# A row recurrence with two attentions and two expert layers: the second copy of hid on GpSimd, idle matmuls in the recurrence, and both attentions in another order

## The chip, the cores and the metric

The program runs on the 8 cores of one Trainium2 chip. Each core takes 2 of the 16 images; they exchange nothing. The time is the device time in microseconds (us) of the slowest core. Three runs of the kernel before took 161.95 to 162.82 us, median 162.61.

## The reference, cut to what matters

```python
x = conv_lstm(x)              # x (16, 96, 16, 16); below, row by row
x = x + mix(group_norm(x))    # 32 groups; x @ Ah along rows, then @ Av along columns
t = tokens(x)                 # 256 tokens of 96 an image
for attention, experts in ((attn_2, ffn_2), (attn_3, ffn_3)):
    t = t + attention(layer_norm(t))   # 6 heads of 16, causal softmax, projection
    t = t + experts(layer_norm(t))     # 4 experts of 384, the top 2 kept, exact gelu

# conv_lstm: for each of 16 image rows (h, c: (batch, 48, 16))
s = conv1x3(h, w_s2s) + conv1x3(row, w_i2s * mask)   # 192 gate channels
o, f, i, g = split(sigmoid(s), 4)
c = f * c + i * g
h = o * tanh(c)
x = x + conv1x1(all_h, w_skip * mask) + b_skip       # behind the last row

# Ah, Av: product of 16 reflections each
A = A - 2 / sum(v * v) * outer(A @ v, v)             # for each row v of Vv, Vh
```

## The kernel before

The kernel is written with one instruction list for each engine, in the order of the code, and semaphores between the engines (`x.then_inc(name, 1)`, `engine.wait_ge(name, n)`). Nothing is scheduled behind the author's back: an engine works through its list, and a wait holds all that stands behind it. Most helpers run an instruction or two, so a line of the profile is a line of a helper, and the order is seen only where the helpers are called.

**The recurrence.** The 16 rows form a ring through the engines. For row r TensorE holds the gate sums in two banks, G and F in one, I and O in the other. `input_gates(r)` (L531, L533) adds the products of the image row, one row ahead of their use; `hidden_gates(r)` (L547, L550) adds those of the previous hidden row and waits for both copies of it. ScalarE then takes the sigmoids (L358, L362, L364). VectorE multiplies (L1059) and updates the cell by a scan (L1062). ScalarE takes the tangent (L366). VectorE writes output gate times tangent into `hid` twice: L1074 into partitions 0 to 47 (semaphore `hid_first`), L1076 into partitions 64 to 111, one column further left (`hid_done`), so that one matmul over 112 partitions sees two taps of the convolution. With that the next row's `hidden_gates` begins.

Other work is put into the gaps of the ring by hand: on VectorE the reflections (`refl...`, L957, L962) and the splitting of weights into high and low parts, in the function that the loop calls between the gates and the copies; on TensorE the skip convolution of rows that are done, transposes and the mixing matrices; on GpSimd the preparation of the reflection vectors (L293 to L299). `keep_warm(bank, products)` (L514) issues matmuls of 512 columns on a tile of zeros, `idle`; nothing reads their results.

**The normalisation.** Group means by matmul, the two mixes (L577), transposes to tokens, layer norm.

**The attentions.** For image b = 0 and 1: the tokens, split in a high and a low part, are projected to queries and keys (L665, L669), rounded (ScalarE) and split (VectorE, L1140). `scores` (L695) gives each query's maximum, which VectorE reduces (`reduce_scores`). `transpose_shift` brings the maxima to TensorE's side, ScalarE copies them (`copy_shift`), and `shifted_scores` (L731 to L747) computes the scores again with the maximum subtracted, for ScalarE's exponentials (`exp`, L431). `weighted_values` (L756) multiplies with the values (`project_v`, `copy_v`). `copy_pv` copies the result, `transpose_pv` (L766) turns it, VectorE divides (`normalise_heads`), `transpose_heads` (L772) turns it back, `copy_heads`, and `project_heads` (L778) projects. VectorE adds it to the tokens and normalises them for the experts. The first attention stands by itself; the second one's image 0 is laced into the first layer's last experts.

**The experts.** For each image and expert two matmul layers with gelu between them; TensorE is busy nearly throughout.

## Time and profile before

The profile is of one execution; its numbers are per core. The stages are read from core 4:

| what | us |
|---|---|
| median of 3 runs (lowest, highest) | 162.61 (161.95, 162.82) |
| the profiled execution's own time; its span | 162.41; 160.6 |
| TensorE, VectorE, ScalarE, GpSimd busy in the span | 142.1, 93.3, 83.2, 20.0 |
| core 4: start | 0 to 5.0 |
| recurrence | 5.0 to 43.6 |
| normalisation and first tokens | 43.6 to 52.2 |
| first attention | 52.2 to 79.4 |
| first experts | 79.4 to 110.1 |
| second attention | 110.1 to 131.7 |
| second experts and the output | 131.7 to 160 |

TensorE is busy for 88% of the span, but in the recurrence and the attentions much of this is short matmuls one after another while a chain goes through other engines; a high share there doesn't mean that TensorE sets the time. The granted clock stands as 1.00 for full speed (2.4 GHz) and 0.50 for half (1.2 GHz). For cores 4 and 7 the view prints 1.00 over the recurrence, for core 2 0.50, although the same matmuls take the same time on all three: the durations are the surer witness.

### The profile page before, as it was taken

The page shows a single profiled execution, that of the slowest core. Times are in us where ns is not written, and L with a number is a line of the kernel's source. Part 1 is how long each engine was busy: PE and PEld are TensorE (multiplying, and loading weights), DVE is VectorE, ACT ScalarE, POOL GpSimd, SP SyncE. Part 2 cuts the span into 40 slices and gives each one's busy share as a digit, 9 for nine tenths or more (in the row PEclk, how much of TensorE's full clock was granted, in tenths as well). Part 3 has the DMA queues.
Part 4 walks back from the last instruction along what each step waited for, and adds up shares of the span by engine and source line. Part 5 has one row for each costly group of instructions (what it writes and reads, how often), then busy time and mean ns, then how long its engine had stood idle before and what let it go on. Part 6 is the DMA issues. An engine that isn't in the chain of part 4 may idle for free.

```text
span 160.6 us, 3693 instructions; the slowest of 8 cores (158.3 to 160.6 us)
## 1 busy us (share of the span) xinstructions
PE 142.1 (88%) x1435; PEld 120.3 (75%) x1435; DVE 93.3 (58%) x365; ACT 83.2 (52%) x225; POOL 20.0 (12%) x40
## 2 busy tenths in 40 slices
PE   6657769999793999979999999989999999999992
PEld 4557657988561888756689998978577768999991
DVE  2468777777858399512118858668247341863621
ACT  3234466565581565648045645636761674465541
POOL 7820000000013000000140132000100014013000
PEclk9999999999999699995699999999999999999999
DMA  5999920000000000000000000000000000000001
GB/s 148 210 343 274 342 83 2 4 0 4 0 0 2 0 4 0 0 4 0 0 0 4 0 0 2 4 0 0 2 4 0 0 0 4 0 0 4 0 0 49
DMA packets 1376, 5.99 MB, mean 37 GB/s; under 512 B 176, under 2 KB 400, under 8 KB 1104
## 3 DMA queue, kind: packets, MB, share of 16 engines
q1 hardware_dynamic: 1200, 5.54, 11.4%
q10 hardware_dynamic: 160, 0.23, 0.4%
q8 instruction: 11, 0.18, 0.4%
q14 instruction: 5, 0.04, 0.1%
HBM read 5.57 MB, written 0.20 MB: 36 GB/s over the span
## 4 chain that ended last, share of the span: by engine, by line
PE 67%; DVE 19%; ACT 5%; issue 4%; DMA 2%; DVEq 0%
PE psum L821 11%; PE psum L514 6%; PE psum L802 4%; PE psum L756 4%; PE psum L806 3%; PE psum L803 3%; PE psum L547 3%; DVE i_cell L1062 3%; DMA lstm_w<-in_lstm 2%; PE psum L665 2%; PE psum L747 2%; PE psum L669 2%; PE psum L731 2%; PE psum L740 2%; ACT cell_tanh L366 2%
## 5 line engine op out<-in xcount | busy, mean ns | idle before, releaser
L448 ACT ACTIVATE act_h<-psum,ffn_w 128x256 f32<-128x256 f32 x48 | 22.5, 474 | 18.8 <-PE psum L806 18.8
L821 PE MATMUL psum<-ffn_w,act_h 128*128 128x96 f32 x192 | 27.9, 271 | 0.0
L821 PEld LDWEIGHTS psum<-ffn_w,act_h 128*128 128x128 f32 x192 | 25.0, 191 | 0.1
L802 PE MATMUL psum<-xh,w_high 128*128 128x256 f32 x48 | 17.3, 361 | 0.2
L514 PE MATMUL psum<-idle 128*128 128x512 f32 x39 | 15.8, 530 | 1.5 <-DVE idle L942 1.5
L547 PE MATMUL psum<-hid,lstm_w 112*48 112x32 f32 x120 | 10.4, 270 | 7.1 <-DVE hid L1076 7.0
L547 PEld LDWEIGHTS psum<-hid,lstm_w 112*48 112x48 f32 x120 | 8.6, 184 | 9.7 <-DVE hid L1074 8.4
L310 POOL TENSOR_TENSOR ln_rstd<-ln_var,half_neg 128x2 f32<-128x2 f32 x8 | 5.6, 703 | 70.5 <-DVE ln_var L1124 70.4
L806 PE MATMUL psum<-xl,w_high 128*128 128x256 f32 x48 | 13.8, 288 | 0.0
L416 ACT ACTIVATE neg_high<-psum,const 112x256 fp32r<-112x256 f32 x24 | 9.9, 473 | 7.0 <-PE psum L669 6.9
L803 PE MATMUL psum<-xh,w_low 128*128 128x256 f32 x48 | 13.5, 280 | 0.0
L1147 DVE TENSOR_REDUCE blk_max<-psum 128x6 f32<-128x768 f32 x12 | 11.4, 955 | 3.3 <-PE psum L704 3.1
L431 ACT ACTIVATE probs_T<-psum 128x384 f32<-128x384 f32 x24 | 10.2, 493 | 5.0 <-PE psum L747 5.0
L514 PEld LDWEIGHTS psum<-idle 128*128 128x128 f32 x39 | 8.8, 246 | 3.9 <-DVE idle L942 1.5
L531 PE MATMUL psum<-image,lstm_w 96*48 96x32 f32 x128 | 11.1, 268 | 0.6 <-DVE lstm_w L949 0.6
L1140 DVE TENSOR_TENSOR qk_split<-psum,neg_high 112x512 fp32r<-112x512 f32 x12 | 8.3, 688 | 5.1 <-ACT neg_high L416 5.0
L533 PE MATMUL psum<-image,lstm_w 96*48 96x30 f32 x128 | 11.1, 266 | 0.0
L1226 DVE SCALAR_TENSOR_TENSOR tok<-psum,gate,tok 128x96 f32<-128x96 f32 x28 | 7.6, 312 | 5.7 <-PE psum L821 5.4
L531 PEld LDWEIGHTS psum<-image,lstm_w 96*48 96x48 f32 x128 | 9.7, 194 | 1.3 <-DVE lstm_w L949 1.3
L550 PE MATMUL psum<-hid,lstm_w 112*48 112x32 f32 x120 | 10.5, 268 | 0.0
L802 PEld LDWEIGHTS psum<-xh,w_high 128*128 128x128 f32 x48 | 9.2, 191 | 1.5 <-issue 1.4
L358 ACT ACTIVATE zero_gf<-psum 112x32 f32<-112x32 f32 x16 | 3.2, 199 | 13.3 <-PE psum L550 10.9
(177 smaller groups left out, 330.6 us busy)
## 6 DMA issues: line engine op xcount, KB each, us to landing
ffn_w<-in_ffn SPq DMA_DIRECT2D x2, 1544.0 KB, 16.7
att_w<-in_att SPq DMA_DIRECT2D x2, 432.0 KB, 12.3
const<-in_const SPq DMA_DIRECT2D x1, 761.5 KB, 7.8
lstm_w<-in_lstm SPq DMA_DIRECT2D x1, 252.4 KB, 5.8
lstm_w<-in_lstm SPq DMA_DIRECT2D x1, 252.0 KB, 3.8
image<-in_x ACTq DMA_DIRECT2D x1, 192.0 KB, 4.0
out<-out_sb SPq DMA_DIRECT2D x2, 96.0 KB, 1.7
vecs<-in_vecs ACTq DMA_DIRECT2D x1, 34.0 KB, 5.6
```

The lines of the kernel that those rows point to most:

```text
L431: nc.scalar.activation(probs_T[:, b, h, :], own_bank(b, SCORES[h // 2][h % 2])[:, 0:3 * HALF], ACT.Exp, scale=QK_SCALE[l]).then_inc(exp_do ...
L448: nc.scalar.activation(act_h[:, b, i % 3, :], own_bank(b, HIDDEN[i % 2])[:, 0:T], ACT.Gelu, bias=part(ffn_w[l], FFN_AT, "b1")[:, i:i + 1]) ...
L514: mm(bank[at][:, 0:n], idle[:, 0:HALF], idle[:, 0:n], start=True, stop=True)
L531: mm(gate_out(r, q), wi[:, 1, q, :], x, start=True, stop=False, skip_group_check=True)
L533: last = mm(gate_out(r, q)[:, :, 1:W], wi[:, 0, q, :], x[:, :, 0:W - 1], start=False, stop=False, skip_group_check=True)
L547: mm(gate_out(r, q), ws[:, 1, q, :], hid[:, r, :, 2:W + 2], start=False, stop=False, skip_group_check=True)
L550: last = mm(gate_out(r, q), ws[:, 0, q, :], hid[:, r, :, 0:W], start=False, stop=True, skip_group_check=True)
L802: mm(out, w1_high[l][:, w], xh[:, cols], start=True, stop=False)
L803: mm(out, w1_low[l][:, w], xh[:, cols], start=False, stop=False)
L806: mm(out, w1_high[l][:, w], xl[:, cols], start=False, stop=True).then_inc(h_mm[b], 1)
L821: last = mm(out[:, t, :], act_h[:, b, i % 3, t * HALF:(t + 1) * HALF], part(ffn_w[l], FFN_AT, "w2")[:, i * C:(i + 1) * C], start=False, st ...
L1147: nc.vector.tensor_reduce(blk_max[:, b, 2 * j:2 * j + 2, :], pair, AX.X, ALU.max).then_inc(s_max[b], 1)
```

## The change

Five things are done at once.

1. The second copy of `hid` (before L1076 on VectorE) is written by GpSimd, from the same two inputs, for rows 0 to 14. GpSimd's four instructions on the reflection vectors are laced between its first copies. ScalarE waits for `hid_done` of the row before ahead of each output gate, since GpSimd now reads that tile.
2. The idle tile is set in two halves, so that two idle matmuls of 256 columns can start after the first half; eleven of 512 follow (before: two and four of 512). Each of the first two input blocks has three idle matmuls behind it, rows 1 to 9 have four behind theirs, rows 10 to 15 three, and ten (before: three) stand around the mixing and six before the first token transposes.
3. First attention: on TensorE the shifted scores, the value projection of image 1, `transpose_heads` and `project_heads` change places; on ScalarE `copy_pv` stands first; on VectorE `normalise_heads` stands before the last maximum.
4. Second attention: three idle matmuls between the scores go, `transpose_heads` and `project_heads` stand earlier; before it, behind the last expert's scores, six idle matmuls become three and the token transposes of image 1 move ahead of the last one; ScalarE rounds those tokens after its fourth exponential.
5. VectorE: the ranks of the gates are split from the weights, with the token split between them; the third query split stands before the first maximum.

```diff
             reflections = vecs[:, 0:H * W].rearrange("p (j w) -> p j w", j=H)
...
+            pool.wait_ge(hid_zeroed, HID_ZEROS)
+            pool.wait_ge(vals_set, 1)
+            for r in range(H - 1):
+                pool.wait_ge(o_done, r + 1)
+                pool.wait_ge(tanh_done, r + 1)
+                nc.gpsimd.tensor_tensor(hid[G1:GM, r + 1, :, 0:W], out_gate[G1:GM, :].rearrange("m (b w) -> m b w", b=B),
+                                        cell_tanh[G1:GM, :].rearrange("m (b w) -> m b w", b=B), ALU.mult).then_inc(hid_done, 1)
...
                 act.wait_ge(o_mm, r + 1)
+                if r:
+                    act.wait_ge(hid_done, r)
                 nc.scalar.activation(out_gate[G1:GM, :], bank[io_bank(r)][G1:GM, 0:BW], ACT.Sigmoid).then_inc(o_done, 1)
...
             for r in range(2):
-                keep_warm(gf_bank(r), 1)
-            keep_warm(7, 4)
+                keep_warm(gf_bank(r), 1, T)
+            pe.wait_ge(idle_set, 2)
+            keep_warm(7, 11)
             pe.wait_ge(masked_w, 1)
             pe.wait_ge(x_loaded, 16)
             input_gates(0)
+            keep_warm(7, 3)
             input_gates(1)
+            keep_warm(7, 3)
...
+                if r < 10:
+                    keep_warm(7, 4)
+                elif r < 15:
+                    keep_warm(5, 3)
+                else:
+                    keep_warm(gf_bank(14), 3)
             skip(len(SKIP_ROWS) - 1)
-            keep_warm(2, 1)
+            keep_warm(2, 2)
             pe.wait_ge(skip_add, len(SKIP_ROWS))
             transpose_image(1)
-
+            keep_warm(3, 2)
...
             mix(1, 0)
+            keep_warm(3, 1)
...
             mix(1, 1)
-            keep_warm(3, 2)
+            keep_warm(3, 5)
...
+            keep_warm(3, 6)
             transpose_tokens(0, 0)
...
                     shifted_scores(l, 1, 0)
+                    transpose_heads(l, 0)
                     shifted_scores(l, 1, 1)
-                    transpose_heads(l, 0)
+                    project_heads(l, 0)
                     shifted_scores(l, 1, 2)
-                    project_heads(l, 0)
                 else:
...
                     weighted_values(l, 0, 0)
+                    scores(l, 1, 0)
                     weighted_values(l, 0, 1)
-                    scores(l, 1, 0)
-                    keep_warm(HIDDEN[0], 3)
                     scores(l, 1, 1)
...
                     shifted_scores(l + 1, 0, 1)
-                    keep_warm(NBANKS + HIDDEN[1], 3)
+                    keep_warm(NBANKS + HIDDEN[1], 2)
                     shifted_scores(l + 1, 0, 2)
-                    keep_warm(NBANKS + HIDDEN[1], 3)
                     transpose_tokens(2 * l + 2, 1)
+                    keep_warm(NBANKS + HIDDEN[1], 1)
...
                 tt(hid[0:FEAT, r + 1, :, 1:W + 1], o, c_tanh, ALU.mult).then_inc(hid_first, 1)
-                if r + 1 < H:
-                    tt(hid[G1:GM, r + 1, :, 0:W], o, c_tanh, ALU.mult).then_inc(hid_done, 1)
...
                 if l + 1 < LAYERS:
                     split_qk(l + 1, 0, 1)
+                    split_qk(l + 1, 0, 2)
                     reduce_scores(l + 1, 0, 0)
-                    split_qk(l + 1, 0, 2)
```

GpSimd, from its last memset to the group norm, before (the reflection vectors; `vecs` are the loaded vectors):

```order
L289 MEMSET vals 128x24
L293 ISA
L293 TENSOR_TENSOR refl_square<-vecs 32x256
L294 COPY refl<-vecs 32x16
L296 TENSOR_SCALAR refl_coef<-refl_coef 32x16
L299 TENSOR_TENSOR refl_vecs<-vecs,refl_coef 32x256
L304 TENSOR_TENSOR gn_rstd<-gn_var,half_neg 96x2
```

The same place now:

```order
L289 MEMSET vals 128x24
L297 ISA
L297 TENSOR_TENSOR hid<-out_gate,cell_tanh 48x2x16
L301 TENSOR_TENSOR refl_square<-vecs 32x256
L297 TENSOR_TENSOR hid<-out_gate,cell_tanh 48x2x16
L303 COPY refl<-vecs 32x16
L305 TENSOR_SCALAR refl_coef<-refl_coef 32x16
L297 TENSOR_TENSOR hid<-out_gate,cell_tanh 48x2x16
L309 TENSOR_TENSOR refl_vecs<-vecs,refl_coef 32x256
L297 TENSOR_TENSOR hid<-out_gate,cell_tanh 48x2x16 x12
```

The four instructions of the reflections now stand one by one behind the copies of rows 0, 1 and 2.

TensorE, one plain row of the recurrence, before (gates from the hidden row, then those from the next image row; two images each):

```order
L547 MATMUL psum<-hid,lstm_w 48x32 x2
L550 MATMUL psum<-hid,lstm_w 48x32 x2
L547 MATMUL psum<-hid,lstm_w 48x32 x2
L550 MATMUL psum<-hid,lstm_w 48x32 x2
L531 MATMUL psum<-image,lstm_w 48x32 x2
L533 MATMUL psum<-image,lstm_w 48x2x15 x2
L531 MATMUL psum<-image,lstm_w 48x32 x2
L533 MATMUL psum<-image,lstm_w 48x2x15 x2
```

And now:

```order
L560 MATMUL psum<-hid,lstm_w 48x32 x2
L563 MATMUL psum<-hid,lstm_w 48x32 x2
L560 MATMUL psum<-hid,lstm_w 48x32 x2
L563 MATMUL psum<-hid,lstm_w 48x32 x2
L544 MATMUL psum<-image,lstm_w 48x32 x2
L546 MATMUL psum<-image,lstm_w 48x2x15 x2
L544 MATMUL psum<-image,lstm_w 48x32 x2
L546 MATMUL psum<-image,lstm_w 48x2x15 x2
L527 MATMUL psum<-idle 128x512 x4
```

Four idle matmuls stand behind the row's gates, ahead of the wait for the next hidden row.

TensorE, end of the first attention, before (`const,heads` is the transpose of the heads, `att_w,heads_T` their projection, `probs_T,vals` the weighted values of image 1):

```order
L772 MATMUL psum<-const,heads 96x128 x2
L731 MATMUL psum<-qk_split 128x256 x2
L733 MATMUL psum<-qk_split 128x128 x2
L740 MATMUL psum<-mask_t,mask_a 128x2x64 x4
L747 MATMUL psum<-shift_T,neg_sel 128x384 x2
L778 MATMUL psum<-att_w,heads_T 128x96 x2
L756 MATMUL psum<-probs_T,vals 32x256 x3
```

And now:

```order
L795 MATMUL psum<-const,heads 96x128 x2
L754 MATMUL psum<-qk_split 128x256 x2
L756 MATMUL psum<-qk_split 128x128 x2
L763 MATMUL psum<-mask_t,mask_a 128x2x64 x4
L770 MATMUL psum<-shift_T,neg_sel 128x384 x2
L801 MATMUL psum<-att_w,heads_T 128x96 x2
L754 MATMUL psum<-qk_split 128x256 x2
L756 MATMUL psum<-qk_split 128x128 x2
L763 MATMUL psum<-mask_t,mask_a 128x2x64 x4
L770 MATMUL psum<-shift_T,neg_sel 128x384 x2
L779 MATMUL psum<-probs_T,vals 32x256 x3
```

A whole group of shifted scores (L754 to L770) that stood ahead of the projection now stands behind it, and ahead of the weighted values.

## Rows read from the trace of the kernel before

**Rows 1.** Busy us by stretch, core 2: PE, PEld, DVE, ACT, POOL, clock, DMA, GB/s.

```profile
5.00:7.30 2.30, 1.02 (x37) 0.94 (x39) 1.07 (x5) 0.78 (x4) 1.99 (x7) 1.00 0.98 266
8.40:56.00 47.60, 38.10 (x498) 31.71 (x499) 34.51 (x161) 25.17 (x93) 3.02 (x5) 0.50 0.26 84
```

**Rows 2.** Timeline, one row, core 7: start, us, engine, line, op, [idle before <-releaser].

```profile
23.71 0.38 PE L547 MATMUL psum<-hid,lstm_w 112*48 112x32 f32 x4 [0.73 <-DVE hid L1076]
...
24.80 0.28 DVE L1062 TENSOR_TENSOR_SCAN i_cell<-zero_gf,i_kept 48x64 f32<-48x64 f32 x1
24.82 0.38 PE L533 MATMUL psum<-image,lstm_w 96*48 96x30 f32 x4
...
25.38 0.19 DVE L1074 TENSOR_TENSOR hid<-out_gate,cell_tanh 48x32 f32<-48x32 f32 x1
...
25.60 0.19 DVE L1076 TENSOR_TENSOR hid<-out_gate,cell_tanh 48x32 f32<-48x32 f32 x1
...
25.94 0.37 PE L547 MATMUL psum<-hid,lstm_w 112*48 112x32 f32 x4
```

**Rows 3.** Timeline, core 2, the gates of row 1.

```profile
7.19 0.28 PE L547 MATMUL psum<-hid,lstm_w 112*48 112x32 f32 x4 [1.24 <-DVE hid L1076]
...
7.81 0.29 PE L533 MATMUL psum<-image,lstm_w 96*48 96x30 f32 x4
...
8.12 0.28 DVE L1062 TENSOR_TENSOR_SCAN i_cell<-zero_gf,i_kept 48x64 f32<-48x64 f32 x1
```

**Rows 4.** Timeline, core 7, start of TensorE.

```profile
1.46 2.93 PE L514 MATMUL psum<-idle 128*128 128x512 f32 x6 [1.46 <-DVE idle L942]
...
5.00 0.38 PE L531 MATMUL psum<-image,lstm_w 96*48 96x32 f32 x4 [0.62 <-DVE lstm_w L949]
```

**Rows 5.** Timeline, core 4, the idle matmuls of the second attention.

```profile
129.03 1.89 PE L514 MATMUL psum<-idle 128*128 128x512 f32 x7
```

**Rows 6.** Timeline, core 7, GpSimd beside VectorE.

```profile
10.20 0.25 POOL L296 TENSOR_SCALAR refl_coef<-refl_coef 32x16 f32<-32x16 f32 x1 [2.39 <-DVE refl_coef L1018]
...
10.54 0.61 POOL L299 TENSOR_TENSOR refl_vecs<-vecs,refl_coef 32x256 f32<-32x256 f32 x1
...
10.64 0.66 DVE L1062 TENSOR_TENSOR_SCAN i_cell<-zero_gf,i_kept 48x64 f32<-48x64 f32 x1
```

**Rows 7.** Timeline, core 7, one of the mixes.

```profile
45.16 1.17 PE L577 MATMUL psum<-spatial,image_T 128*96 128x256 f32 x2
```

**Rows 8.** Timeline, core 4, projections and first scores, both layers.

```profile
53.48 0.53 PE L665 MATMUL psum<-xh,qkv_high 128*112 128x256 f32 x1
...
57.56 0.47 PE L695 MATMUL psum<-qk_split 48*128 48x128 f32 x2
...
115.60 0.37 PE L665 MATMUL psum<-xh,qkv_high 128*112 128x256 f32 x1 [0.47 <-ACT xh L407]
...
118.13 1.50 PE L756 MATMUL psum<-probs_T,vals 128*32 128x256 f32 x24
```

**Rows 9.** Timeline, core 4, the first attention's second half.

```profile
71.56 0.55 PE L766 MATMUL psum<-const,pv_sb 96*128 96x96 f32 x4 [1.06 <-ACT pv_sb L436]
...
73.99 0.39 PE L731 MATMUL psum<-qk_split 48*128 48x256 f32 x2
...
74.92 0.69 PE L778 MATMUL psum<-att_w,heads_T 97*128 97x96 f32 x4
...
78.37 0.43 PE L654 MATMUL psum<-const,ln_x 128*96 128x128 f32 x2 [0.17 <-DVE ln_x L1129]
```

**Rows 10.** Timeline, core 4, the second attention.

```profile
99.38 0.37 PE L669 MATMUL psum<-xl,qkv_high 128*112 128x256 f32 x1 [0.34 <-DVE xl L1135]
...
106.24 0.33 PE L695 MATMUL psum<-qk_split 48*128 48x128 f32 x2 [0.68 <-DVE qk_split L1140]
...
113.95 0.96 PE L514 MATMUL psum<-idle 128*128 128x512 f32 x3
...
120.16 0.96 PE L514 MATMUL psum<-idle 128*128 128x512 f32 x3
```

More of the change, by code:

```diff
@@ L940, in _ @@
                                  nc.vector.tensor_scalar)
-            nc.vector.memset(idle[:].bitcast(F32), 0.0).then_inc(idle_set, 1)
+            for columns in (slice(0, T), slice(T, 2 * T)):
+                nc.vector.memset(idle[:, columns].bitcast(F32), 0.0).then_inc(idle_set, 1)
             dve.wait_ge(hid_zeroed, 1)
@@ L1200, in shares, with ranks @@
                     step(tt(same, other, own, ALU.is_equal))
-                def weights():
+                def ranks():
                     step(tt(same, same, tri.unsqueeze(1).to_broadcast(cube), ALU.mult))
@@ L1205, in weights @@
                     step(nc.vector.tensor_reduce(rank, more, AX.X, ALU.add))
+                def weights():
                     step(stt(kept, rank, 1.5, prob, ALU.is_lt, ALU.mult))
@@ L1210, in weights @@
                     tt(gate[:, tiles, :], kept, total.unsqueeze(2).to_broadcast(wide), ALU.mult).then_inc(gate_done[b], 1)
-                return differences, shares, weights
+                return differences, shares, ranks, weights
             gate_scalar = gate[:].unsqueeze(3)
@@ L1248, in _ @@
                 first = 2 * l
-                differences, shares, weights = zip(*(gate_steps(l, b) for b in range(B)))
+                differences, shares, ranks, weights = zip(*(gate_steps(l, b) for b in range(B)))
                 if l == 0:
@@ L1265, in _ @@
                         split_qk(l, 1, j)
-                    for j in range(NJ):
-                        reduce_scores(l, 1, j)
+                    reduce_scores(l, 1, 0)
+                    reduce_scores(l, 1, 1)
+                    normalise_heads(l, 0)
+                    reduce_scores(l, 1, 2)
                     make_shift(l, 1)
-                    normalise_heads(l, 0)
                 add_attention(l, 0)
@@ L1276, in _ @@
                 shares[0]()
+                ranks[0]()
                 weights[0]()
@@ L1297, in _ @@
                     norm_apply(first + 2, 0)
-                weights[1]()
+                ranks[1]()
                 if l + 1 < LAYERS:
                     split_tokens(first + 2, 0)
+                weights[1]()
                 add_expert(l, 1, 0)
```

42 lines of the change are left out of this document (23 added, 19 removed).

## The prediction

> **What bounds the kernel now.** I read the granted clock by stretch first, then the timeline of one row of the recurrence, then the waits in the two attentions; the two expert stages only to see that TensorE is busy there throughout. No single engine bounds the kernel: the recurrence is a ring TensorE, ScalarE, VectorE, TensorE with a full stop per row, the attentions are chains with TensorE in them, and the experts are TensorE's own length.
>
> The clock. On core 2 the record gives TensorE its upper level, 2.4 GHz, around 5 us and the lower, 1.2 GHz, from 8 us to 56 us [rows 1]. On core 7 the view prints full speed for the same time, but its matmuls contradict it: the four that open a row take 0.38 us there [rows 2], against 0.28 on core 2 in its early stretch [rows 3]. I take core 7's and core 4's recurrence for the lower level, and the first projections too (below). What stood before the rise on core 2 was the six idle matmuls; on core 7 the same six raised nothing. Core 2 fell back once only the small gate matmuls were left.
>
> The ring of one row at the lower level: gates begin at 23.71, the scan at 24.80, the first copy of hid at 25.38, the second at 25.60, and the next row's gates at 25.94, 2.23 us after the last [rows 2]. At the upper level the scan comes 0.93 after the gates instead of 1.09 [rows 3]: a row is worth 0.16. VectorE's own work after the gates (the multiply before the scan) is what holds it there, so doubling the clock gives no more.
>
> **The change, part by part.** The sum is against the profiled execution, 162.41 us (span 160.6), which lies 0.2 below the median of the runs, 162.61.
>
> Idle matmuls at the start. Before, six of them take 2.93 us from 1.46 on, and the first gates start at 5.00, when the masked weights are there [rows 4]. Now the work of twelve stands ahead of the gates and starts some 0.2 earlier, as the memset that they wait for is cut in two. At 2.93/6 = 0.49 each they last to about 7.1, at the upper level's 1.89/7 = 0.27 [rows 5] to 4.5. With the clock rising on the way I take 6.0, 1.0 late. Then two gate blocks with three idle matmuls behind each: at the upper level a block takes from 7.19 to the end of its last matmul at 8.10, 0.91 [rows 3], so 2 x (0.91 + 3 x 0.27) = 3.4 before row 1's gates, where the ring needed 2.2 (from 5.00 on core 7 to 7.19 on core 2, which start alike [rows 3, 4]). Less drains that overlap, 0.6 to 1.2 late. Cost taken: 1.6; ends 0.3 and 3.2.
>
> Rows 1 to 15. At the upper level a row's TensorE work is 0.91 plus 4 x 0.27, 2.0, just under a ring of 2.07: the idle matmuls fit. In the rows with a skip, a transpose or the selections it is some 0.1 to 0.3 over; I count 0.4 in all. Fourteen steps at 0.16 give 2.2. In the six or so rows where the work that the program puts beside the gates on VectorE is last, what counts instead is that the second copy leaves VectorE, 0.22 (25.38 to 25.60 [rows 2]); together 2.5. One row loses: GpSimd's product for the reflection vectors, 0.61 [rows 6], moves behind its third copy, and VectorE's next dot waits for it; against that goes the stall that it causes now, a scan of 0.66 instead of 0.28 [rows 2, 6]. I take 0.3. Rows: 2.5 - 0.4 - 0.3 = 1.8 gained; ends 0.5 and 3.
>
> The copy on GpSimd. No row shows a 48 x 32 product there. From above it is 0.61, for eight times the elements; from below 0.19, VectorE's; nearest is its small operation of 0.25 [rows 2, 6]. If it starts soon after VectorE's first, at 25.45, and takes 0.26, it is done at 25.71 where VectorE's second is done at 25.79: 0.08 a row, 1.2 in fifteen. But if it cannot read beside VectorE's first copy it starts at 25.57 and ends at 25.83, some 0.05 late, 0.75 in fifteen. The row for that is the same scan: it starts 0.10 after GpSimd's product and takes 0.38 too long, so the two do keep each other out [rows 6]. I take nothing; ends 1.2 gained and 3.75 lost (below). The new wait of ScalarE for hid_done before the output gate is free: TensorE waited for the same copy before that row's gates, and behind it queue only the tangent and copies of that row.
> The Trainium skill says, in SBUF — State Buffer, section Who interferes with whom, that a VectorE instruction with two SBUF inputs contends with a GpSimd instruction that reads SBUF, the second one to issue being blocked. Both copies are of that kind, so by the page the copy is the late one, 0.75 us worse in the sum than what I take; the 0.66 us scan agrees.
>
> The normalisation of the image. Two mixes of 1.17 us at the lower level [rows 7] stand one behind the other on the path; at the upper one each should be about half a microsecond shorter. Ten idle matmuls, three before, stand around them now, in front of matmuls that may be ready: 2 in front of the second transpose, 2 before the group means, 5 before the tokens. At 0.27 I give back 0.5 of 1.0. Gain 0.5; ends -0.5 and 1.0. Six more before the token transposes lie in the wait for the layer norm and cost nothing as long as they are quick (1.6).
>
> The first projections. Eighteen matmuls from 53.48 to 57.56 at the lower level, 4.08; the same eighteen in the second layer, at the upper, from 115.60 to 118.13, 2.53 [rows 8]. Gain 1.55, end 0.8, if ScalarE's rounding becomes the slower of the two.
>
> First attention. TensorE idles 1.06 before the transposes of the weighted values, until ScalarE has copied them [rows 9]; the copy now comes first on ScalarE, and the value projection that stood ahead moves behind. And the output projection, at 74.92, goes ahead of the last shifted scores, which begin at 73.99: 0.93 [rows 9]. What ends the stage, the token transpose at 78.37, waits for the layer norm behind that projection (0.17 idle, VectorE) [rows 9], so both count: 2.0. Next in line are the seven idle matmuls before that transpose, 1.89 [rows 5], issued behind the first weighted values: about as late, so 2.0 is also the cap. Ends 1.0 and 2.2.
>
> Second attention. The low part of the tokens ahead of the gate weights takes TensorE's 0.34, the third split ahead of the first maximum the 0.68 [rows 10]: 1.0. Three idle matmuls before the token transposes (0.96) and three between the scores (0.96) leave the path [rows 10]: 1.9. Sum 2.9; ends 1.5 and 3.3. The splitting of the ranks from the weights on VectorE only lets the tokens in between; the first expert's addition comes some 0.7 later, and TensorE does not wait for it before the third expert.
>
> Sum: 162.41 + 1.6 - 1.8 - 0 - 0.5 - 1.55 - 2.0 - 2.9 = 155.3 us.
>
> **Rivals.** First, slower: the clock stays at the lower level through the recurrence. A row's own gates last there until 25.20, 1.49 after 23.71 [rows 2], and four idle matmuls at 0.43 to 0.49 make 3.2 to 3.4 against a ring of 2.23: each row is then TensorE's, 1.0 longer in nine rows, and with three idle matmuls 0.6 longer in five. That is 12 more, with the start 14; the attention orders give back 4.9: 171 us. It decides within the first two rows. For it: six idle matmuls raised the clock on core 2 and not on core 7. Against: eleven long ones without a pause are twice that, and it fell only where nothing but small matmuls was left.
> Second: the two engines keep each other out in both directions. The copy waits for VectorE's first (0.05), and VectorE's next product then waits for the copy; at the 0.25 of a small GpSimd operation a row [rows 6] this is 3.75 over fifteen rows, 159 us. The scan of 0.66 speaks for it; that VectorE has time to spare in plain rows, against. This is the case that the page's rule above points to.
> Third: the orders change nothing, because ScalarE's exponentials or VectorE's maxima are last there anyway: 155.3 + 4.9 = 160.2. For it: what TensorE's waits end on there is ScalarE's or VectorE's work each time [rows 9, 10]. Against: that work itself starts earlier by these orders.
> Fourth: the copy gains its 1.2 and the start loses 0.5 only: 153.
>
> **How the numbers follow.** The forecast has 0.56, the first rival 0.05, the second 0.11, the third 0.12, the fourth 0.14; 0.02 is for no change at all. The likeliest case alone is 153.5 to 157.5; to hold eight in ten the range takes in the fourth with its copy at best, and most of the second and third: 151.5 to 160.5. Half a per cent, 0.8 us, is about what can be told from no change. All cases but the first and the last lie below 161.8: faster 0.92, same 0.02, slower 0.06.
>
> **What would show it.** The granted clock at 2.4 GHz from before 8 us on, on every core; gates to scan 0.93; a plain row near 2.05; the first gates near 6, row 1's near 9; the copy on GpSimd of 0.25 to 0.3, ending about where VectorE's second ended; the last copy of hid at about the same time as now; the eighteen projections in 2.5; no idle microsecond before the transposes of the weighted values; the seven idle matmuls last before the token transposes. Wrong would be gates that wait behind idle matmuls in plain rows, a granted clock of 0.5 in the recurrence, or an attention whose exponentials begin no earlier after its projections than before.

## The result, and the profile after

The changed kernel takes 153.38 us (median of 4 runs), the kernel before 162.72 on the same chip; the ratio is 0.943, 95% interval [0.939, 0.947]. The profiled execution of the changed kernel took 153.24, its span is 151.4. Each kernel is compared with the kernel before on its own chip; medians are of all runs, ratios and the words faster and slower of undisturbed ones, in which neither a die nor a single core fell behind.

Busy time and the chain that ended last, on the page of the changed kernel:

```profile
PE 142.3 (94%) x1509; PEld 117.8 (78%) x1509; DVE 90.1 (60%) x351; ACT 82.3 (54%) x225; POOL 24.0 (16%) x55
...
PE 85%; DVE 6%; ACT 3%; issue 2%; POOL 2%; DVEq 0%; POOLq 0%
PE psum L527 17%; PE psum L844 13%; PE psum L825 5%; PE psum L779 4%; PE psum L829 4%; PE psum L826 4%; PE psum L560 3%; PE psum L754 2%; PE psum L688 2%; PE psum L692 2%; PE psum L770 2%; PE psum L718 2%; PE psum L544 2%; PE psum L763 2%; PE psum L689 2%
```

TensorE is as long busy as before (142.1), but the span is shorter by 9. The idle matmuls (L527) now head the chain with 17%. That doesn't make them cost 17% of the time: they stand on the path where TensorE reaches its wait at about the moment at which the wait ends.

Where the time went is read best stage by stage, since in most stages the cores of an execution, and two executions, agree within 0.05 us. The table is from the timeline of core 4, in us. The two middle columns are experiments told below: the orders of the attentions alone, and these with the idle matmuls but both copies on VectorE.

| stage, from and to | before | orders | orders, idle matmuls | changed |
|---|---|---|---|---|
| start to the gates of row 1 | 7.68 | 7.81 | 8.22 | 9.45 |
| to the end of the last copy of hid | 35.91 | 35.91 | 34.22 | 33.72 |
| to the first token transposes | 8.66 | 8.66 | 7.23 | 7.23 |
| to the first projections | 1.23 | 1.22 | 0.99 | 0.98 |
| to the first exponential | 11.81 | 11.69 | 10.29 | 10.29 |
| to the first experts | 14.07 | 12.13 | 12.15 | 12.13 |
| to the second layer's first projections | 19.21 | 19.23 | 19.22 | 19.22 |
| to the second experts | 33.12 | 30.25 | 30.26 | 30.24 |
| to the last instruction | 25.83 | 25.83 | 25.83 | 25.83 |

The first stage is the one in which the cores differ. Over the eight cores the gates of row 1 begin at 6.94 to 8.56 us before, 7.17 to 8.53 with the orders, 8.22 to 9.66 with the idle matmuls and 8.33 to 9.61 in the changed kernel: the 1.23 between the last two columns is chance on core 4, not the copy.

The start of the changed kernel on core 4, where [rows 4] show the one before on core 7 (start, length, engine and line, operation):

```profile
1.19 5.49 PE L527 MATMUL psum<-idle 128*128 128x256 f32 x13 [1.19 <-DVE idle L966]
6.61 0.36 PE L544 MATMUL psum<-image,lstm_w 96*48 96x32 f32 x4
...
9.45 0.28 PE L560 MATMUL psum<-hid,lstm_w 112*48 112x32 f32 x4
```

The thirteen idle matmuls take 5.49 here and 4.33 on core 5: the sooner the clock is up, the shorter they are. That it is up by the gates of row 1 is seen in their 0.28, the time of core 2's early stretch [rows 3], where core 7 took 0.38 [rows 2].

One plain row, core 4, to be held against [rows 2]:

```profile
20.82 0.28 PE L560 MATMUL psum<-hid,lstm_w 112*48 112x32 f32 x4
...
21.66 1.20 PE L527 MATMUL psum<-idle 128*128 128x512 f32 x4
21.75 0.29 DVE L1086 TENSOR_TENSOR_SCAN i_cell<-zero_gf,i_kept 48x64 f32<-48x64 f32 x1
...
22.33 0.19 DVE L1098 TENSOR_TENSOR hid<-out_gate,cell_tanh 48x32 f32<-48x32 f32 x1
22.44 0.25 POOL L297 TENSOR_TENSOR hid<-out_gate,cell_tanh 48x32 f32<-48x32 f32 x1 [1.76 <-ACT cell_tanh L378]
...
22.83 0.28 PE L560 MATMUL psum<-hid,lstm_w 112*48 112x32 f32 x4
```

The row takes 2.01 us for 2.23. From the gates to the scan it is 0.93 for 1.09. GpSimd's copy begins 0.11 behind VectorE's and ends at 22.69, 0.36 behind VectorE's start; before, the second copy ended 0.41 behind it.

Not every row is plain. The last one, same core:

```profile
40.18 0.19 DVE L1098 TENSOR_TENSOR hid<-out_gate,cell_tanh 48x32 f32<-48x32 f32 x1 [0.29 <-ACT cell_tanh L378]
40.40 0.69 DVE L1006 TENSOR_TENSOR w_low<-ffn_w,w_high 128x512 fp32r<-128x512 f32 x1
40.64 0.57 POOL L297 TENSOR_TENSOR hid<-out_gate,cell_tanh 48x32 f32<-48x32 f32 x1 [2.69 <-ACT cell_tanh L378]
...
41.35 0.28 PE L560 MATMUL psum<-hid,lstm_w 112*48 112x32 f32 x4 [1.26 <-POOL hid L297]
```

Here the copy starts 0.46 behind VectorE's and takes 0.57, and TensorE waits for it. Twelve kernels were run to take the change apart and to follow such places up.

### The profile page after: what moved, and what is told of

Its sections match the earlier page's. It is cut to its first block, busy times and chain, and to the rows that moved or that the text cites. A ratio compares the mean times of both kernels' runs of the same rounds, so it can differ in the third digit from the quotient of the medians.

```text
span 151.4 us, 3874 instructions; the slowest of 8 cores (150.2 to 151.4 us)
## 1 busy us (share of the span) xinstructions
PE 142.3 (94%) x1509; PEld 117.8 (78%) x1509; DVE 90.1 (60%) x351; ACT 82.3 (54%) x225; POOL 24.0 (16%) x55
## 4 chain that ended last, share of the span: by engine, by line
PE 85%; DVE 6%; ACT 3%; issue 2%; POOL 2%; DVEq 0%; POOLq 0%
PE psum L527 17%; PE psum L844 13%; PE psum L825 5%; PE psum L779 4%; PE psum L829 4%; PE psum L826 4%; PE psum L560 3%; PE psum L754 2%; PE psum L688 2%; PE psum L692 2%; PE psum L770 2%; PE psum L718 2%; PE psum L544 2%; PE psum L763 2%; PE psum L689 2%
## 5 line engine op out<-in xcount | busy, mean ns | idle before, releaser
L527 PE MATMUL psum<-idle 128*128 128x512 f32 (+1 forms) x113 | 36.5, 445 | 1.2 <-DVE idle L966 1.2
L527 PEld LDWEIGHTS psum<-idle 128*128 128x128 f32 x113 | 20.7, 204 | 5.0 <-DVE idle L966 1.2
L560 PEld LDWEIGHTS psum<-hid,lstm_w 112*48 112x48 f32 x120 | 5.5, 123 | 8.1 <-DVE hid L1098 6.6
L326 POOL TENSOR_TENSOR g_exp<-euler,g_diff 128x8 f32<-128x8 f32 x4 | 6.5, 1636 | 19.3 <-DVE g_diff L1213 19.3
L829 PEld LDWEIGHTS psum<-xl,w_high 128*128 128x128 f32 x48 | 9.0, 188 | 0.3
L826 PEld LDWEIGHTS psum<-xh,w_low 128*128 128x128 f32 x48 | 9.2, 191 | 0.0
L560 PE MATMUL psum<-hid,lstm_w 112*48 112x32 f32 x120 | 6.9, 212 | 2.3 <-POOL hid L297 2.3
L297 POOL TENSOR_TENSOR hid<-out_gate,cell_tanh 48x32 f32<-48x32 f32 x15 | 4.1, 273 | 28.0 <-ACT cell_tanh L378 28.0
## 6 DMA issues: line engine op xcount, KB each, us to landing
ffn_w<-in_ffn SPq DMA_DIRECT2D x2, 1544.0 KB, 16.4
```

The costliest lines, as they stand in the source:

```text
L527: mm(bank[at][:, 0:n], idle[:, 0:HALF], idle[:, 0:n], start=True, stop=True)
L560: mm(gate_out(r, q), ws[:, 1, q, :], hid[:, r, :, 2:W + 2], start=False, stop=False, skip_group_check=True)
L826: mm(out, w1_low[l][:, w], xh[:, cols], start=False, stop=False)
L829: mm(out, w1_high[l][:, w], xl[:, cols], start=False, stop=True).then_inc(h_mm[b], 1)
```

## The experiments

**The orders alone, and the idle matmuls without the copy.** The first kernel is the one before with parts 3 to 5 of the change as the diff has them; the second, whose edit stands here, is the changed kernel with the second copy back on VectorE and GpSimd's list as it was. Together with both kernels they split the change into three steps.

```diff
-            for r in range(H - 1):
-                pool.wait_ge(o_done, r + 1)
...
                 tt(hid[0:FEAT, r + 1, :, 1:W + 1], o, c_tanh, ALU.mult).then_inc(hid_first, 1)
+                if r + 1 < H:
+                    tt(hid[G1:GM, r + 1, :, 0:W], o, c_tanh, ALU.mult).then_inc(hid_done, 1)
```

> The kernel before with the orders of both attentions alone: no idle matmuls added in the recurrence and the normalisation, both copies on VectorE. Theory: the orders are worth 1.9 in the first attention and 2.9 in the second, whatever the clock was in the recurrence: 162.7 - 4.8 = 157.9 us. Rival: half of the first attention's gain comes from a clock that is up by then: 159 us. The difference from this kernel to the one with VectorE's copy is then what the idle matmuls are worth: about 4 by theory.

> The changed kernel with the second copy of hid back on VectorE, GpSimd's reflections in their old place, and ScalarE's added wait gone. Theory (the copy on GpSimd is worth little): a plain row goes from 2.02 to 2.07, and rows with long work on VectorE lose up to 0.22, together about 1.3 slower; against that the step after the third row gets shorter by about 0.3 (GpSimd's 0.6 us product is out of VectorE's way) and the fifteenth by about 0.6 (GpSimd's late copy there is gone): 153.4 to 154.2 us. Rival (the copy carries the gain of the recurrence): 0.2 a row, 156 us. Rival (the copy costs, as the two engines keep each other out): 152.5 us.

Measured: orders alone 157.24, ratio 0.966 [0.959, 0.974]; with the idle matmuls 154.14, ratio 0.947 [0.938, 0.955]. The orders give 1.9 and 2.9 in the table, in the two attentions and nowhere else, and these stages are as long with the recurrence at either clock. The idle matmuls then give 1.7 in the rows, 1.4 in the normalisation and 1.6 from the token transposes to the first exponential, and cost 0.4 at the start on this core, 0.4 to 2.5 on the eight. The copy gives 0.5, all in the rows. The theories held in their sums, and the rival that the copy carries the recurrence falls; but two parts of the copy's theory missed and made up for each other, 0.64 for 0.3 at the third step and 0.12 for 0.6 at the last. From the orders to the idle matmuls the whole kernel gains 3.1 where about 4 were expected.

Scan to scan, rows 0 to 15, core 4, with both copies on VectorE and then in the changed kernel:

```
2.69 2.07 2.45 2.43 2.24 2.07 2.07 2.06 2.24 2.43 2.10 2.56 2.32 2.82 2.55
2.68 2.02 3.09 2.22 2.02 2.01 2.02 2.02 2.17 2.21 2.17 2.55 2.12 2.59 2.67
```

A plain row gains 0.05. Five rows in which VectorE's own work is late gain 0.20 to 0.23. The third step loses 0.64 and the last 0.12. Of the 0.64 only part is new: in the kernel before that step took 2.81, with the scan held beside GpSimd's product as in [rows 6] (0.65 on core 4). With the idle matmuls and both copies on VectorE the scan begins 0.10 ahead of the product, and both keep their usual lengths:

```profile
11.23 0.28 DVE L1074 TENSOR_TENSOR_SCAN i_cell<-zero_gf,i_kept 48x64 f32<-48x64 f32 x1
11.33 0.61 POOL L299 TENSOR_TENSOR refl_vecs<-vecs,refl_coef 32x256 f32<-32x256 f32 x1
```

So 0.36 of the idle matmuls' 1.7 is this stall, gone by a shift in time.

**The copy alone,** on the kernel before.

```diff
-                if r + 1 < H:
-                    tt(hid[G1:GM, r + 1, :, 0:W], o, c_tanh, ALU.mult).then_inc(hid_done, 1)
```

> The kernel before with the second copy on GpSimd (and its reflections between the copies, and ScalarE's wait) alone. Theory: the copy's gain does not hang on the clock: plain rows go from 2.23 to 2.18, the step to the fourth scan from 2.81 to about 3.1, the last from 2.55 to about 2.7, the recurrence from 35.9 to 35.4 us between the second row's gates and the last copy, and the kernel is 0.3 to 0.6 faster: about 162.1. Rival: at the lower clock TensorE's own matmuls fill the gap: 35.9, no change.

Measured: 161.27 in one run, beside a median of 162.37. Plain rows go from 2.23 to 2.18, the third step is 3.08, the last 2.84. Between the gates of row 1 and the last copy that leaves 35.78 for 35.91, less than the 35.4 expected: the last step was put at 2.7, and the rows that select and transpose are held by TensorE at the lower clock (the eleventh step is 2.38 for 2.22). The rest is not in the rows: the normalisation falls from 8.66 to 8.30. GpSimd's power and VectorE's next step there, before:

```profile
50.44 1.55 POOL L310 TENSOR_TENSOR ln_rstd<-ln_var,half_neg 128x2 f32<-128x2 f32 x2 [2.54 <-DVE ln_var L1124]
51.63 0.57 DVE L1129 TENSOR_SCALAR ln_x<-tok,ln_mv,ln_rstd 128x96 f32<-128x96 f32 x2 [0.45 <-POOL ln_rstd L310]
```

With the copy on GpSimd, and nothing else changed:

```profile
50.13 1.52 POOL L320 TENSOR_TENSOR ln_rstd<-ln_var,half_neg 128x2 f32<-128x2 f32 x2 [2.53 <-DVE ln_var L1134]
50.95 0.57 DVE L1139 TENSOR_SCALAR ln_x<-tok,ln_mv,ln_rstd 128x96 f32<-128x96 f32 x2
```

VectorE starts 1.19 after the first power before, 0.82 with the change: 0.37, as much as the scan lost beside GpSimd's product [rows 6]. GpSimd's second power and VectorE's step become ready at about the same time; before, VectorE was held, in the other kernels it wasn't. What decides between them is not shown: the wait also goes in the kernel with idle matmuls and no copy, where the normalisation takes 7.23.

**No idle matmuls in the rows, and half of them.** The start, the normalisation and the rest stay as changed.

```diff
                 if r < 10:
-                    keep_warm(7, 4)
+                    keep_warm(7, 2)
                 elif r < 15:
-                    keep_warm(5, 3)
+                    keep_warm(5, 2)
```

> The changed kernel without the idle matmuls of rows 1 to 15; those at the start, around the mixes and before the tokens stay. Theory: small gate matmuls alone don't hold the clock, so it falls back to 1.2 GHz within the recurrence on every core; a plain row goes from 2.02 us to about 2.18 (0.16 a row, the difference that core 2 showed before), some 2 us over thirteen rows, the first mix and the projections lose another 1 to 2.5, and the rows in which TensorE was late behind idle matmuls give back 0.5: 156 to 157.5 us. Rival: the long train at the start is enough, the clock stays, and only the 0.5 comes back: about 153.

> The changed kernel with two idle matmuls behind each of the rows 1 to 14, for four (rows 1 to 9) and three. [...] Rival: two are enough, the clock stays at 2.4 GHz on all cores, plain rows take 2.02 as before, and the rows late behind idle matmuls give back 0.3 to 0.6: 152.8 to 153.1.

Measured: without them 157.75 and 157.84, ratio 0.970 [0.958, 0.981]; their cores' mean granted clock is 0.88, where the changed kernel's is near 1.00. The theory (156 to 157.5) has the direction and falls a little short; the rival (153) falls. The only trace is of an execution of 236.93 us, which shows nothing of these two, so the place of the fall is not seen. With half of them 163.64, ratio 1.007 [1.003, 1.011]: 0.3 to 1.1% slower than the kernel before. Busy time and clock by stretch of the half, core 5 and then core 4 (columns as in [rows 1]):

```profile
core 5: us, PE busy (x) PEld busy (x) DVE busy (x) ACT busy (x) POOL busy (x), PEclk, DMA share, GB/s
8.00:15.00 7.00, 6.10 (x123) 4.28 (x121) 3.16 (x17) 2.29 (x12) 2.40 (x7) 1.00 0.98 302
18.00:51.00 33.00, 33.00 (x387) 24.92 (x385) 18.81 (x85) 15.07 (x56) 3.09 (x11) 0.50 0.10 32
```

```profile
core 4: us, PE busy (x) PEld busy (x) DVE busy (x) ACT busy (x) POOL busy (x), PEclk, DMA share, GB/s
8.00:15.00 7.00, 5.27 (x105) 3.54 (x103) 3.49 (x19) 2.17 (x12) 2.03 (x6) 1.00 1.00 303
18.00:51.00 33.00, 27.83 (x427) 20.18 (x427) 25.18 (x113) 19.78 (x75) 5.00 (x13) 1.00 0.10 35
```

The same program, and in this execution the clock is back at 1.2 GHz by 18 us on seven of eight cores, on one it stayed (that core's span is 150.0, the others' 159.9 to 161.8); in the other nine it stayed on none to three. On core 5 TensorE is then busy without a gap, 33.00 of 33.00: at the lower clock gates and two idle matmuls are longer than the ring, and a plain row takes 2.57 for the 2.23 of the kernel before [rows 2], the later ones 2.8 to 3.7. So half the idle matmuls is worse than none: they no longer hold the clock, and they still take TensorE's time. The rival (two are enough) falls on seven cores.

**A shorter train at the start:** eight long idle matmuls for eleven.

```diff
-            keep_warm(7, 11)
+            keep_warm(7, 8)
```

> The changed kernel with eight instead of eleven long idle matmuls ahead of the first gates. In its trace the long idle matmuls follow each other in 0.43 us until the clock is up, between 4.0 and 7 us on the eight cores, and on the slowest cores the first gates start at 6.6, 1.4 later than before. Theory: the idle matmuls behind the gates finish raising the clock on the late cores, the first gates start up to 1.2 us earlier there, and the kernel is 0.5 to 1.2 faster: 152.2 to 152.9. Rival: on the late cores the clock doesn't rise, their rows are then set by TensorE's gates and idle matmuls at half clock, some 1 us a row: 165 us or more.

Measured: 158.85, between 154.03 and 174.18; in each of three of the four runs a single core is 4.6 us or more behind the other seven. One such core in the profiled execution, core 4:

```profile
15.28 2.08 PE L527 MATMUL psum<-idle 128*128 128x512 f32 x4
15.54 0.19 DVE L1098 TENSOR_TENSOR hid<-out_gate,cell_tanh 48x32 f32<-48x32 f32 x1 [0.29 <-ACT cell_tanh L378]
15.66 0.25 POOL L297 TENSOR_TENSOR hid<-out_gate,cell_tanh 48x32 f32<-48x32 f32 x1 [2.31 <-ACT cell_tanh L378]
17.29 0.38 PE L560 MATMUL psum<-hid,lstm_w 112*48 112x32 f32 x4
```

The copies are done by 15.91, the gates start at 17.29, behind four idle matmuls at the lower clock: 2.08 for the 1.20 of a plain row above. Its rows take 3.43 us each, up to 24 us; then the clock rises and they take 2.02. The experiment's rival is shown on this core, and with it the mechanism of the prediction's first rival, a row set by TensorE, near the 3.2 to 3.4 worked out there. The fourth run, without such a core, is no faster than the changed kernel either (154.03 for the 152.2 to 152.9 expected). With eleven long idle matmuls and those of the rows, one run of 32 has a single core so late (160.21, in the kernel with both copies on VectorE; no trace): the three matmuls make it rare, and whether they exclude it is not shown.

**Three idle matmuls less behind the second input block.**

```diff
             input_gates(1)
-            keep_warm(7, 3)
```

> The changed kernel without the three idle matmuls behind the second block of input gates. In its trace the gates of the second row start 1.19 us after the tangent of the first, against 0.54 in a plain row. Theory: TensorE is late there by its idle matmuls: 0.65 shorter, 152.7 to 152.8 us. Rival: the clock then rises late or falls, as the three are needed on the late cores: 154 us or more.

Measured: 152.82, ratio 0.942 [0.934, 0.949]. The first step goes from 2.68 to 2.04 on core 4, and the clock is up on every core. The theory held, 0.64 for 0.65 in that step.

**GpSimd's product ahead of its third copy.**

```diff
-                if r == 2:
                     pool.wait_ge(refl_step, 4)
                     pool.wait_ge(refl_start, 1)
                     nc.gpsimd.tensor_tensor(refl_vecs[:], reflections, ...
```

> The changed kernel with GpSimd's product for the reflection vectors issued straight behind the scaling of its coefficients, ahead of the third copy of hid instead of behind it. In the changed kernel VectorE's next dot waits for that product until 1.12 us after the tangent, and the step from the third scan to the fourth is 3.09 us; with the copy on VectorE, and the product where it was before, it was 2.45. Theory (VectorE's wait is all of it): that step comes to 2.2 to 2.5, the one before it may grow by up to 0.4 (the product then stands beside the scan of that row, which took 0.66 instead of 0.28 before): 0.3 to 0.8 shorter, 152.6 to 153.1 us. Rival (the product only moves the stall one row up, and GpSimd's third copy comes late behind it): no gain, 153.4 or more.

Measured: 153.04, ratio 0.942 [0.936, 0.948]. The third step goes from 3.09 to 2.58, a little outside the 2.2 to 2.5 expected, and the others stay. Core 4:

```profile
11.09 0.61 POOL L308 TENSOR_TENSOR refl_vecs<-vecs,refl_coef 32x256 f32<-32x256 f32 x1
11.20 0.65 DVE L1085 TENSOR_TENSOR_SCAN i_cell<-zero_gf,i_kept 48x64 f32<-48x64 f32 x1
...
12.25 0.25 POOL L297 TENSOR_TENSOR hid<-out_gate,cell_tanh 48x32 f32<-48x32 f32 x1 [0.55 <-ACT cell_tanh L377]
12.36 0.17 DVE L980 SCALAR_TENSOR_TENSOR refl_prod<-refl,vecs 32x16 f32<-32x16 f32 x1
```

VectorE's dot (L980) no longer waits, but the scan beside the product is 0.65 long instead of 0.28, as in [rows 6]: of 0.88 (3.09 to the 2.21 of such a row) 0.37 comes back as that stall.

**VectorE's split moved out of the last row.**

```diff
-                if r == 15:
-                    low_part(0, 1, 2)
-                    split_b2(1)
...
                     make_shift(l, 1)
+                    low_part(0, 1, 2)
+                    split_b2(1)
                     normalise_heads(l, 0)
```

> The changed kernel with VectorE's split of weights and of the second bias (0.69 and 0.60 us) moved from behind the fifteenth hid copy into the first attention, where VectorE waits. In the changed kernel GpSimd's fifteenth copy starts 0.48 us after the tangent and takes 0.57, where the other fourteen start after 0.14 and take 0.25. Theory A: VectorE's split keeps GpSimd out; then the copy is as quick as the others and the row 0.6 shorter: 152.7 us. Theory B: GpSimd comes late by itself (0.48), and only the long run of it is VectorE's: 0.3 shorter, 153.1 us. Theory C: neither: no change, 153.4.

Measured: 153.16, ratio 0.942 [0.933, 0.951]. GpSimd's last copy, core 4:

```profile
40.47 0.19 DVE L1095 TENSOR_TENSOR hid<-out_gate,cell_tanh 48x32 f32<-48x32 f32 x1 [0.29 <-ACT cell_tanh L378]
40.92 0.25 POOL L297 TENSOR_TENSOR hid<-out_gate,cell_tanh 48x32 f32<-48x32 f32 x1 [2.69 <-ACT cell_tanh L378]
```

It takes 0.25 again, but it still starts 0.45 behind VectorE's copy instead of 0.11. So theory B holds: the long run was VectorE's split, the late start is GpSimd's own. The last step is 2.36 for 2.67. The time of the whole fell by less than the runs can tell, as on some cores another row of this kernel takes 0.2 to 1.3 longer (the sixth step, 2.47 on core 4, 3.31 on core 0): TensorE stalls there, while the weights are still loading; why is not shown. It isn't this edit or the copy: the changed kernel has it on two cores (2.17 and 2.47), the one with both copies on VectorE on one (2.85).

**Four edits together:** the product early, the split moved, the last second copy back on VectorE, and five idle matmuls for seven at the end of the first attention.

```diff
-            for r in range(H - 1):
+            for r in range(H - 2):
                 pool.wait_ge(o_done, r + 1)
...
-                keep_warm(HIDDEN[1], 7)
+                keep_warm(HIDDEN[1], 5 if l == 0 else 7)
...
+                if r == H - 2:
+                    tt(hid[G1:GM, r + 1, :, 0:W], o, c_tanh, ALU.mult).then_inc(hid_done, 1)
```

> The changed kernel with four edits: GpSimd's product for the reflections ahead of its third copy; the split of weights and bias moved from the last row into the first attention; the fifteenth second copy back on VectorE; and five instead of seven idle matmuls at the end of the first attention. Theory: 0.5 from the first (step to the fourth scan 2.2 to 2.5 for 3.09), 0.6 from the second and third together (step to the last scan 2.06 for 2.67), 0.5 from the fourth (the token transposes start 0.54 behind the layer norm that they need): 151.8 us, by 150.6 to 152.3. Rival: each wait is followed by another one just as late, and the sum is under 0.5.

Measured: 152.56, ratio 0.940 [0.934, 0.947]. By stage on core 4: third step 2.59, last step 2.06, and 11.71 for 12.13 to the first experts, as expected, 1.5 together; but the normalisation takes 7.57 for 7.23, and the whole stays outside the theory's 150.6 to 152.3. Its row:

```profile
43.96 0.16 DVE L1119 TENSOR_SCALAR gn_var<-psum 96x2 f32<-96x2 f32 x1 [0.42 <-PE psum L664]
...
44.58 0.72 POOL L313 TENSOR_TENSOR gn_rstd<-gn_var,half_neg 96x2 f32<-96x2 f32 x1 [8.02 <-DVE gn_var L1119]
```

GpSimd's power starts 0.46 behind its operand; in the changed kernel it was 0.15. This power now stands where the fifteenth copy had stood in GpSimd's list.

**The same with a memset in that place,** and without the three idle matmuls of above.

```diff
+            nc.gpsimd.memset(refl_square[:, 0, 0:1], 0.0)
             pool.wait_ge(setup, SETUP_N)
             pool.wait_ge(gn_step, 4)
```

> The four edits of the run before, without the three idle matmuls behind the second input block, and with a memset of 32 values that nobody reads put into GpSimd's list behind its fourteenth copy. In the run with the four edits the fifteenth copy was gone from GpSimd, and its next instruction, the power for the group norm, began 0.46 us after its operand instead of 0.15, and the normalisation took 7.57 instead of 7.24. Theory: GpSimd is 0.33 late at a place in its list, whatever stands there; the memset takes the place, and the power is on time again: 7.24, and 0.65 from the idle matmuls: 151.6 us. Rival: the power is late for another reason (ScalarE's or VectorE's work beside it): 7.57 as before, 151.9.

Measured: 151.58, ratio 0.932 [0.926, 0.937]. GpSimd on core 4:

```profile
36.61 0.09 POOL L311 MEMSET refl_square<- 32x1 f32 x1
...
43.94 0.15 DVE L1119 TENSOR_SCALAR gn_var<-psum 96x2 f32<-96x2 f32 x1 [0.42 <-PE psum L664]
...
44.24 0.72 POOL L314 TENSOR_TENSOR gn_rstd<-gn_var,half_neg 96x2 f32<-96x2 f32 x1 [7.55 <-DVE gn_var L1119]
```

The power is on time again and the normalisation takes 7.24, so the rival falls. The delay of 0.31 to 0.35 belongs to a place in GpSimd's list: the copy that stood there had it, the power that moved there had it, and the power moved on by one is free of it. The memset itself is not late, it starts 0.06 behind the end of the fourteenth copy; if the delay is still there, it lies in the long wait behind it. What the place is, no run shows. The Trainium skill says, in Runtime: NRT & Kernel Launch, section Instruction fetch mechanics, that an engine's instructions are streamed in blocks and that crossing a block's end is mostly hidden; no run here shows whether this is such a crossing.

**Fewer idle matmuls in the rows that start late behind them:** rows 9 to 13.

```diff
+                keep_warm(7 if r < 10 else 5 if r < 15 else gf_bank(14),
+                          {9: 3, 10: 2, 11: 2, 12: 1, 13: 2}.get(r, 4 if r < 10 else 3))
```

> The kernel with the five edits and the memset, and fewer idle matmuls in the rows whose next gates start late behind them (row 9: three for four; rows 10, 11 and 13: two, row 12: one for three). In the changed kernel the gates follow the tangent there by 0.68, 0.62, 0.69, 0.92 and 0.63 us, against 0.54 in plain rows. Theory: the gates come at 0.54 to 0.6, the clock stays: 0.4 to 0.8 faster, 150.8 to 151.2. Rival: VectorE's work beside the gates is last there anyway: under 0.2. Rival: the clock falls in those rows: 153 or more.

Measured: 151.07, ratio 0.929 [0.921, 0.937], the fastest kernel of this study. Only one step falls by more than 0.02, from 2.18 to 2.02 on core 4; in two of the others the timeline has VectorE's own work last, as the first rival had it. By stages it is worth 0.2, the rival's size; that the median lies in the theory's 150.8 to 151.2 is luck, as the rest of the 0.5 between the medians is within their spread.

## Why the prediction was right, and where its terms were off

The forecast was 155.3 with a range of 151.5 to 160.5; measured 153.38. By its own steps, on core 4 (numbers from the table):

- **The clock.** Forecast up before 8 us on all cores; shown by the gates of row 1 (0.28 on every core), by the idle matmuls, 4.33 to 5.49 us on the eight cores, and by the half number of them, which lets it fall. Gates to scan 0.93: exact.
- **The start:** 1.6 lost forecast, 1.77 on core 4 (0.2 to 2.2 on the eight). The sum held, but its two parts made up for each other: the first gates come 1.40 late for 1.0, and from there to row 1's 0.37 is lost for 0.6. The shorter train shows why the first part can't simply be had back; the three idle matmuls behind the second block can.
- **The rows:** 1.8 gained forecast, 2.2 measured. Plain rows gain 0.21 against the kernel before (2.23 to 2.02): 0.16 from the clock, as forecast, and 0.05 from the copy, which was put at nothing, from 0.08 gained or 0.05 lost. The rows in which VectorE is late gain about 0.2, as forecast, and all of it from the copy: with the clock up and both copies on VectorE they take 2.43, 2.24, 2.43 and 2.82, as before. The row of GpSimd's product takes 3.09, where the late row behind it takes 2.22: 0.87 for the wait, less the 0.37 of the stall, 0.5 lost for the 0.3 taken, since VectorE's dot waits for all of the product, and behind it a chain of dots. The last row loses 0.12 (2.67 for 2.55), which was not in the sum.
- **The normalisation:** 0.5 forecast, 1.4 measured; this term was mis-sized by 0.9, the largest miss. The two mixes take 0.66 and 0.65 for 1.17 [rows 7], as forecast, but they don't give their 1.0 on the path. From the end of the last copy on, the first mix starts 0.35 earlier, as the transposes ahead of it run at the upper clock. The second mix ends 1.01 earlier, 0.37 behind the first, as it now waits for the group statistics. VectorE's step behind it starts 0.87 earlier, as GpSimd's power is last there now. The image transposes add 0.2, and 0.37 came from VectorE's step behind GpSimd's power, which was not in the sum at all. The 0.5 taken for the idle matmuls is next to nothing: each stands where TensorE waits anyway.

```profile
44.75 0.66 PE L590 MATMUL psum<-spatial,image_T 128*96 128x256 f32 x2
...
48.95 1.52 POOL L320 TENSOR_TENSOR ln_rstd<-ln_var,half_neg 128x2 f32<-128x2 f32 x2 [1.99 <-DVE ln_var L1146]
...
49.77 0.57 DVE L1151 TENSOR_SCALAR ln_x<-tok,ln_mv,ln_rstd 128x96 f32<-128x96 f32 x2
```

- **The first projections:** 1.55 forecast, 1.52 to the first exponential, and 0.25 more ahead of them. The rows show that the eighteen end in 2.5, as forecast, and that the scores then wait 0.35 for VectorE, which [rows 8] had not:

```profile
51.38 0.36 PE L688 MATMUL psum<-xh,qkv_high 128*112 128x256 f32 x1
...
53.60 0.27 PE L692 MATMUL psum<-xl,qkv_high 128*112 128x256 f32 x1
54.22 0.33 PE L718 MATMUL psum<-qk_split 48*128 48x128 f32 x2 [0.35 <-DVE qk_split L1162]
```

- **The first attention:** 2.0 forecast, 1.94 measured, and by the path named. The transposes have no idle time ahead of them, the projection of the heads precedes the last shifted scores, and the seven idle matmuls are last: the layer norm is done at 72.31, the token transposes begin at 72.85 (compare [rows 9]). Two matmuls less took 0.42 off.

```profile
66.34 0.53 PE L789 MATMUL psum<-const,pv_sb 96*128 96x96 f32 x4
...
68.92 0.69 PE L801 MATMUL psum<-att_w,heads_T 97*128 97x96 f32 x4
...
71.14 1.88 PE L527 MATMUL psum<-idle 128*128 128x512 f32 x7
...
71.74 0.57 DVE L1151 TENSOR_SCALAR ln_x<-tok,ln_mv,ln_rstd 128x96 f32<-128x96 f32 x2 [0.81 <-POOL ln_rstd L320]
...
72.85 0.38 PE L677 MATMUL psum<-const,ln_x 128*96 128x128 f32 x2
```

- **The second attention:** 2.9 forecast, 2.88 measured, by the steps named: the two waits give 1.13 for 1.0, the idle matmuls before the token transposes 1.02 for 0.96, the rest 0.73 for 0.96.
- **The sum:** core 4 gained 8.4 where the terms make 7.2. The profiled execution gained 9.2: its slowest core before was core 7, 0.9 behind core 4 at the end, whose first attention took 16.4 us for 14.1. There the granted clock is 0.57 from 72 to 80 us, and the seven idle matmuls, 1.89 on core 4, take 3.31. The sum took its first attention from core 4 and missed that; in the traced execution of the changed kernel this stage takes 12.13 to 12.16 on every core. On core 7, before:

```profile
76.18 3.31 PE L514 MATMUL psum<-idle 128*128 128x512 f32 x7
```

- **The rivals.** The first (the clock stays low) didn't happen in the changed kernel, but its mechanism and its price per row are shown by the shorter train. The second (the engines keep each other out) has its rows, 0.57 for a copy that starts 0.24 behind VectorE's split of 0.69 and 0.65 for a scan that starts 0.11 behind GpSimd's product of 0.61: both end 0.12 to 0.15 behind the other's end. Where less of the first is left, 0.08 at the two short copies of a plain row and 0.18 at a product that starts behind the scan (0.28), neither gets longer. That is where the Trainium skill's rule (SBUF — State Buffer, section Who interferes with whom) and this trace meet: the long instructions agree with it, and for the short copies the row gives 0.05 gained where the working by the rule had 0.05 lost. The third (the orders change nothing) falls with the orders alone, 4.9 us. The fourth (153, the copy gains) is the nearest in its number, by luck: of its two steps the copy's gain is shown, but 0.5 instead of 1.2, and the cheap start is not; the difference came from the normalisation, the projections and core 7's first attention.

## What to carry to other kernels

Read a stage's gain on one core from its own first and last rows: here that resolves 0.05 us, where the whole kernel's runs resolve 0.8. A stage that differs from core to core, as the start did, needs all of them. Idle matmuls that hold the clock can be too few: with half of them in every row the clock fell and they became the bound, with fewer in five rows it stayed, so try fewer and none as well as more, and look at the slowest core of several runs. When a copy is given to another engine, look at what stands behind it in that engine's list, and at the longest instruction that can stand beside it: against the copy on VectorE the plain rows gained 0.05 each, and two such places took back 0.76.

## What was not expected of the hardware

- The clock rose at a different time on each core, with the same list: the thirteen idle matmuls took 4.33 to 5.49 us. What the train is worth is read on the slowest core.
- With two idle matmuls a row, the clock fell on seven cores of the traced execution and stayed on the eighth.
- GpSimd was 0.31 to 0.35 us late at one place in its list, with a copy there and with a power; with a memset put ahead, neither the memset nor the power was late.
- VectorE's step behind GpSimd's power was 0.37 late in the kernel before and the one with the orders alone, and not in the others.
